# A hand-ordered recommendation kernel: layer work moved forward by up to a tile, a ninth table picked on TensorE in two more blocks, and turns paired with other pieces

## The chip, the cores and the metric

One core of a Trainium2 chip runs the whole kernel. The metric is the device time of one execution in microseconds (us); for this kernel the median of 3 runs. One execution was also profiled, and all trace rows come from that one.

## The reference, cut to what matters

There are 2048 samples, 26 integer features, 26 tables of 128-wide rows, and a dense vector of 128 for each sample.

```
e = stack([tbl_f[ids[:, f]] for f in 0..25], axis=1)     # (2048, 26, 128)
sd = einsum('bfd,bd->bf', e, dense)                      # 26 products with dense
ss = einsum('bfd,bgd->bfg', e, e)                        # products of feature pairs
z = concat([dense, sd, ss[:, iu, ju]], axis=1)           # iu < ju
h = concat([z, dense], axis=1)
h = relu(h @ W_top1 + b_top1)                            # 607 -> 512
h = relu(h @ W_top2 + b_top2)                            # 512 -> 256
y = h @ W_top3                                           # 256 -> 1
```

The tables of features 0, 7, 8, 10, 15, 22 and 23 have 1000 rows, those of 24 and 6 have 1250; these nine are the list HOT. The other tables have 1000 to 125000 rows.

## The kernel before, in words

**Tiles, blocks and groups.** 128 samples are a tile (0 to 15), two tiles a block (0 to 7). The layers run over a group (GROUPS): groups 0 to 6 hold two tiles each, group 7 is tile 14, group 8 tile 15. Group 5 is tiles 10 and 11, group 6 tiles 12 and 13.

**Two ways to fetch a row.** For a feature that isn't picked, GpSimd (POOL) issues one indirect DMA per tile and feature (a gather, L488) into a ring of eight buffers (rows_in), each for up to four features, a "turn group"; dense goes with the first. TensorE turns them by transposes (`turn`, L510) into turn_ps, a single PSUM bank, and ScalarE (ACT) copies them to vecs (L863, L865). A turn waits for its gathers and for the copy of the turn ahead of it. For a picked feature the table lies in SBUF as a high and a low part in chunks of 125 rows. VectorE (DVE) makes one-hot columns from the ids (`hots`, L731; up to four chunks in one instruction, a ring of three), and TensorE multiplies: a `pick` step is two matmuls over 256 columns (L527, L529), one chunk of one table for one block. A table of 1000 rows has 8 steps, one of 1250 has 10. HOT_TABLES says how many of the nine tables are picked in each block. ACT copies the results to picked (L842) and places them in vecs (L880).

**Bursts.** A tile has four bursts. Each begins with `products` (L546), 64 matmul instructions that give the pair products of a quarter of the tile; then comes a list of pieces, from `between(t, i)`. DVE copies the products to gram after the second and fourth burst. Picks of a later block are spread over the bursts by steps_after. Pieces that follow a group's last tile: `rows` (transposes of gram, L563, four fills of up to 8 features, copied to pairs_row by ACT for the first and third fill and by DVE for the second and fourth, L694), `pairs` (transposes of pairs_row, L575, three, copied by DVE, L756), `layer1` (four parts, L590 and L594, relu on ACT L904), `layer2` (two parts, L610, relu L910) and `layer3` (L621, copy L915).

**What orders the work.** Every engine runs its share of one list in program order. All pieces of rows, pairs and layers share two PSUM banks (mlp_ps) in the order of the list (use_at): `take_bank` waits until the piece two ahead of this one has been copied out. `layer2` waits for all four parts of `layer1`, `layer3` for both of `layer2`, `pairs` for the copies of `rows`, `layer1` for those of `pairs`. Up to tile 12 the lists are computed; those of tiles 13, 14 and 15 and the tail stand in `ending()`, where `some(n)` is n picks, `place` is ACT's placing of picked rows, and a, b, c are groups 5, 6 and 7. Products of a tile wait for all its turn copies and placed picks.

Of the kernel before, what the change touches and what calls it, by code (L numbers as in the profile page):

```python
# [52 lines left out]
HOT_TABLES = [8, 8, 9, 8, 9, 8, 9, 8]  # L53
# [15 lines left out]
def dlrm_kernel(nc, dense, ids, id_columns, tables, w1, b1, w2, b2, w3, out):  # L69
# [78 lines left out]
    def mixed(picks, others):  # L148

        out = []  # L150
        for n, piece in enumerate(others):
            out += [piece] + picks[-(-len(picks) * n // len(others)):-(-len(picks) * (n + 1) // len(others))]
        return out if others else list(picks)
# [22 lines left out]
    for g, e in enumerate(g_last[:G - 3]):  # L176

        after[e + 1, 0] += rows_of(g)[:2]
        after[e + 1, 1] += rows_of(g)[2:]
        after[e + 1, 2] += pairs_of(g)[:1]  # L180
        after[e + 1, 3] += pairs_of(g)[1:]

        if g == G - 4:
            break
        layers = layer1_of(g) + layer2_of(g) + layer3_of(g)
        start, end = BURSTS * (e + 2), BURSTS * (g_last[g + 1] + 1) + 2
        for n, part in enumerate(layers):
            after[divmod(start + (end - start) * n // len(layers), BURSTS)].append(part)

# [3 lines left out]
    def last_copied(c):  # L193

        features = [f for f in range(C) if first_pair[f] < (c + 1) * PC]
        on_dve = sum(f in LAST_ON_DVE for f in features)
        return on_dve, len(features) - on_dve

    def ending():
# [14 lines left out]
        rows_b, pairs_b, l1_a, l2_a = rows_of(b), pairs_of(b), layer1_of(a), layer2_of(a)  # L214
# [60 lines left out]
    with ctx:  # L275
# [218 lines left out]
        def _(pe):  # L494
# [493 lines left out]
```

How the kernel before makes its waits and increments, by code:

```python
        def wait_taken(eng, number):  # L365
            eng.wait_ge(bank_taken[number % 2], number // 2 + 1)
# [39 lines left out]
        @block.sync  # L407
# [3 lines left out]
            def load_dense(t):  # L411
                k = group_at[t]
                if k >= E_RING:
                    sp.wait_ge(turned, k - E_RING + 1)
                sp.dma_start(rows_in[:, k % E_RING, 0, :],
                             dense.rearrange("(p t) d -> t p d", t=TILES)[t]).then_inc(dense_landed[t % 2], 16)
# [1 line left out]
            def load_ids(u):  # L418
                if u >= ID_RING:
                    sp.wait_ge(hot_made, hots_to[u - ID_RING + 1])
                m = len(units[u][1])
                sp.dma_start(id_rows[:, u % ID_RING, 0:m * WIDE].rearrange("p (m n) -> p m n", m=m),
                             unit_ids(u).unsqueeze(0).to_broadcast([P, m, WIDE])
                             ).then_inc(id_rows_landed[u % ID_RING], 16)
# [4 lines left out]
            load_ids(1)  # L429
            load_table(sp, 3)
            load_ids(2)
            load_table(sp, 5)
            load_table(sp, 6)
            load_dense(1)
            load_table(sp, 7)
            load_ids(3)
            for i in range(HOT_TABLES[1], NH):
                if room_of[i] in room_of[:i]:
                    sp.wait_ge(table_lo, lows_to[1 + max(k for k in range(i) if room_of[k] == room_of[i])])
                load_table(sp, i)
            load_ids(4)
            sp.dma_start(w1_dense[:, :], w1[0:D, :]).then_inc(weights_landed, 16)
```

## Time and profile before

| | |
|---|---|
| median of 3 runs (us) | 399.36 (398.74 to 401.42) |
| the profiled execution: its time; its span (us) | 398.28; 396.5 |
| TensorE matmul (PE) busy, share of the span | 358.0 us, 90% |
| TensorE weight load (PEld) | 324.5 us, 82% |
| VectorE | 226.0 us, 57% |
| ScalarE | 182.1 us, 46% |
| GpSimd | 267.2 us, 67% |
| mean granted TensorE clock, as a share of full speed | 0.987 |

Busy shares are means over the whole span, and stages differ in what holds them. The span runs from the first instruction of the program to the last one; the execution's time is 1.8 us longer. In a timeline row the first number is the start in us from the span's start, the second the stretch that the row covers, which for matmuls reaches past the start of the next row because matmuls are pipelined; a bracket gives idle time of the engine ahead of the row and what ended it. The distance between two starts is what an instruction costs in a stream.

### The profile page before, as it was taken

To read this page: it belongs to the slowest core of one execution; us is meant where nothing else is said; L and a number is where in the kernel's file an instruction comes from. 1 tells how busy PE (TensorE), PEld (TensorE's weight loads), DVE (VectorE), ACT (ScalarE), POOL (GpSimd) and SP (SyncE) were. 2 spreads that over 40 slices of the span, in tenths; PEclk is the share of its full clock that TensorE was granted. 3 is DMA by queue.
4 is the path that set the end of the run, shared out by engine and by line. 5 is a ranking of instruction groups with operands and counts; after the bars stand their busy time and mean duration, and the time that the engine had idled before them with its cause. 6 is when DMAs were issued, how large, how long until landed. Compare 5 with 4: busy or idle time off the path is not lost.

```text
span 396.5 us, 13967 instructions
## 1 busy us (share of the span) xinstructions
PE 358.0 (90%) x6221; PEld 324.5 (82%) x6221; DVE 226.0 (57%) x323; ACT 182.1 (46%) x507; POOL 267.2 (67%) x290
## 2 busy tenths in 40 slices
PE   0758879996999999999999999999999899998876
PEld 0657869996899999899889989998889778786876
DVE  3899788895856588346634573556445553112040
ACT  3595463445135362355534553555345626435332
POOL 3777777777777777777777777777777777770000
PEclk9999999998999999999999999999999999999699
DMA  7999753434233233333423133233442221110000
GB/s 195 251 249 253 136 124 93 137 86 113 67 91 91 77 94 78 78 87 91 84 81 89 53 90 81 67 86 86 83 88 57 61 57 55 53 56 15 0 3 2
DMA packets 24475, 36.07 MB, mean 91 GB/s; under 512 B 6909, under 2 KB 18173, under 8 KB 24417
## 3 DMA queue, kind: packets, MB, share of 16 engines
q1 hardware_dynamic: 14930, 15.16, 17.9%
q0 software_dynamic: 9024, 18.50, 17.1%
q10 hardware_dynamic: 462, 1.54, 1.4%
q8 instruction: 49, 0.80, 0.8%
q14 instruction: 10, 0.07, 0.1%
HBM read 35.16 MB, written 0.01 MB: 89 GB/s over the span
## 4 chain that ended last, share of the span: by engine, by line
PE 65%; POOL 20%; issue 8%; DMA 3%; ACT 3%; DVE 1%
POOL rows_in L488 20%; PE pick_ps L527 11%; PE pick_ps L529 10%; PE mlp_ps L594 10%; PE gram_ps L546 9%; PE turn_ps L510 7%; PE mlp_ps L610 6%; PE mlp_ps L590 4%; PE mlp_ps L575 3%; DMA rows_in<-tbl,ids_sb 2%; PE mlp_ps L563 2%; DMA ids_sb<-ids 1%; PE mlp_ps L621 1%; ACT pairs_row L694 1%; ACT vecs L865 1%
## 5 line engine op out<-in xcount | busy, mean ns | idle before, releaser
L488 POOL DMA_INDIRECT rows_in<-tbl,ids_sb x282 | 266.4, 945 | 90.0 <-issue 83.5
L731 DVE TENSOR_TENSOR hots<-id_rows,row_of 125x1024 fp32r<-125x1024 int32 (+1 forms) x145 | 167.9, 1178 | 94.4 <-PE pick_ps L529 93.1
L527 PE MATMUL pick_ps<-hots,tab_hi 125*128 125x256 f32 x558 | 160.7, 318 | 17.7 <-DVE hots L731 17.3
L529 PE MATMUL pick_ps<-hots,tab_lo 125*128 125x256 f32 x558 | 142.7, 285 | 0.0
L527 PEld LDWEIGHTS pick_ps<-hots,tab_hi 125*128 125x128 f32 x558 | 107.7, 193 | 21.8 <-issue 18.4
L529 PEld LDWEIGHTS pick_ps<-hots,tab_lo 125*128 125x128 f32 x558 | 108.2, 194 | 0.8
L865 ACT COPY vecs<-turn_ps 128x128 f32<-128x128 f32 (+3 forms) x140 | 61.6, 521 | 53.1 <-PE turn_ps L510 51.8
L510 PE MATMUL turn_ps<-ident,rows_in 128*128 128x128 f32 x298 | 49.5, 286 | 10.4 <-DMA rows_in<-tbl,ids_sb 5.8
L546 PEld LDWEIGHTS gram_ps<-vecs 128*26 128x26 f32 x4096 | 44.0, 103 | 17.1 <-issue 4.4
L546 PE MATMUL gram_ps<-vecs 128*26 128x26 f32 x4096 | 53.4, 191 | 5.0 <-issue 1.8
L594 PE MATMUL mlp_ps<-pairs_col,w_pairs 117*128 117x256 f32 (+1 forms) x192 | 45.2, 372 | 0.0
L510 PEld LDWEIGHTS turn_ps<-ident,rows_in 128*128 128x128 f32 x298 | 32.9, 142 | 13.5 <-DMA rows_in<-tbl,ids_sb 6.2
L594 PEld LDWEIGHTS mlp_ps<-pairs_col,w_pairs 117*128 117x128 f32 x192 | 35.8, 197 | 4.6
L904 ACT ACTIVATE hidden<-mlp_ps,b_sb 128x256 f32<-128x256 f32 (+1 forms) x32 | 14.8, 461 | 49.5 <-PE mlp_ps L594 49.5
L610 PE MATMUL mlp_ps<-hidden,w_sb 128*128 128x256 f32 (+1 forms) x144 | 30.8, 358 | 1.2 <-ACT hidden L923 0.5
L742 DVE COPY gram<-gram_ps 128x416 f32<-128x416 f32 x32 | 18.7, 585 | 22.7 <-PE gram_ps L546 22.6
L694 ACT COPY pairs_row<-mlp_ps 64x104 f32<-64x104 f32 (+20 forms) x128 | 26.2, 205 | 8.0 <-PE mlp_ps L563 6.6
L880 ACT COPY vecs<-picked 128x128 f32<-128x128 f32 (+2 forms) x83 | 29.8, 523 | 0.1
L842 ACT COPY picked<-pick_ps 128x512 f32<-128x512 f32 (+1 forms) x35 | 20.4, 582 | 18.9 <-PE pick_ps L529 18.8
L610 PEld LDWEIGHTS mlp_ps<-hidden,w_sb 128*128 128x128 f32 x144 | 24.0, 190 | 4.1 <-issue 0.7
L694 DVE COPY pairs_row<-mlp_ps 64x72 f32<-64x72 f32 (+9 forms) x80 | 16.3, 204 | 16.2 <-PE mlp_ps L563 15.2
L863 ACT COPY dense_col<-turn_ps 128x128 f32<-128x128 f32 x16 | 4.3, 266 | 36.1 <-PE turn_ps L510 36.1
(54 smaller groups left out, 179.4 us busy)
## 6 DMA issues: line engine op xcount, KB each, us to landing
id_rows<-id_columns SPq DMA_DIRECT2D x32, 256.0 KB
rows_in<-tbl,ids_sb POOLq DMA_INDIRECT x282
rows_in<-dense SPq DMA_DIRECT2D x16, 64.0 KB
vecs<-tbl SPq DMA_DIRECT2D x2, 448.0 KB
w_pairs<-W_top SPq DMA_DIRECT2D x3, 234.0 KB
w_pairs<-tbl SPq DMA_DIRECT2D x1, 560.0 KB
hidden<-tbl SPq DMA_DIRECT2D x1, 560.0 KB
w_sb<-W_top SPq DMA_DIRECT2D x1, 512.0 KB
```

What stands on the lines that cost most here:

```text
L488: nc.gpsimd.indirect_dma_start(rows_in[:, k % E_RING, i, :], None, tables[f], bass.IndirectOffsetOnAxis(ap=ids_sb[:, t * F + f:t * F + f + ...
L510: mm = nc.tensor.transpose(turn_ps[:, i * P:(i + 1) * P], rows_in[:, k % E_RING, i, :], ident[:, :])
L527: nc.tensor.matmul(out, tab_hi[0:KR, chunk_at[i] + c, :], hots[0:KR, a % HOT_RING, k, :], start=(c == 0), stop=False)
L529: mm = nc.tensor.matmul(out, tab_lo[0:KR, chunk_at[i] + c, :], hots[0:KR, a % HOT_RING, k, :], start=False, stop=(c == chunks[i] - 1))
L546: mm = nc.tensor.matmul(gram_ps[h][QUAD * j:QUAD * j + C, q * C:(q + 1) * C], flat[:, s * V + 1:(s + 1) * V], flat[:, s * V:s * V + C], st ...
L594: mm = nc.tensor.matmul(mlp_ps[b][:, 0:n], w1_pairs[0:PC, c, m * P:(m + 1) * P], pairs_col[0:PC, c, 0:GROUPS[g], :, :].rearrange("p k j q ...
L610: mm = nc.tensor.matmul(mlp_ps[b][:, 0:n], w2_sb[:, k, m * P:(m + 1) * P], h1[:, k, hid(g):hid(g) + n], start=(k == 0), stop=(k == M1 - 1))
L694: op = copy(pairs_row[0:w, :, first_pair[f]:first_pair[f] + C - f], src[:, :, f:C])
L731: nc.vector.tensor_tensor(hots[0:KR, a % HOT_RING, 0:w, :], id_rows[0:KR, u % ID_RING, at:at + WIDE].unsqueeze(1).to_broadcast([KR, w, WIDE]),
L842: nc.scalar.copy(picked[:, n % PICK_RING, a:b + 1:max(1, b - a), :], pick_ps[u % 2][:, 0:len(pair) * WIDE].rearrange("p (m n) -> p m n", n ...
L865: op = nc.scalar.copy(slot[:, :, pos:pos + n], turn_ps[:, i * P:(i + n) * P].rearrange("p (v s) -> p s v", v=n))
L880: op = nc.scalar.copy(slot_vecs(t)[:, :, pos:pos + m], picked[:, n % PICK_RING, at:at + m, k * P:(k + 1) * P].rearrange("p v s -> p s v"))
```

## The change

1. HOT_TABLES: the ninth table (feature 6) is also picked in blocks 3 and 5 (tiles 6, 7, 10, 11). It has then 20 pick steps more, and the four tiles have one gather and one transpose fewer each (17 gathers instead of 18).
2. `between`: a burst's turns and other pieces are no longer strung in one list with picks behind each. The first turn and the first piece stand together, with picks behind the two.
3. Group 4's layers end one burst earlier. All of group 5's `rows`, `pairs` and `layer1` stand in tile 12 (`layer1` stood in tile 13's last burst), its `layer2` in tile 13's first bursts. The last bursts of tiles 13 and 14 are reordered: `layer1` of group 6 begins in tile 13, `layer2` of group 6 opens the last burst of tile 14.
4. `pairs` waits for each fill of `rows` only at the first chunk that needs it.

```diff
-HOT_TABLES = [8, 8, 9, 8, 9, 8, 9, 8]
+HOT_TABLES = [8, 8, 9, 9, 9, 9, 9, 8]
...
-        for n, piece in enumerate(others):
-            out += [piece] + picks[...]
+        for n, pieces in enumerate(others):
+            out += pieces + picks[...]
...
-    for g, e in enumerate(g_last[:G - 3]):
+    for g, e in enumerate(g_last[:G - 4]):
...
-        if g == G - 4:
-            break
         layers = layer1_of(g) + layer2_of(g) + layer3_of(g)
-        start, end = BURSTS * (e + 2), BURSTS * (g_last[g + 1] + 1) + 2
+        start, end = BURSTS * (e + 2), BURSTS * (g_last[g + 1] + 1) + (2 if g < G - 5 else 1)
...
+    after[LAST - 3, 0] += rows_of(G - 4)
+    after[LAST - 3, 1] += pairs_of(G - 4)
+    after[LAST - 3, 2] += layer1_of(G - 4)[:2]
+    after[LAST - 3, 3] += layer1_of(G - 4)[2:]
...
-        out = {(LAST - 2, i): some(2) for i in range(BURSTS - 1)}
+        out = {(LAST - 2, i): some(1) + l2_a[i:i + 1] + some(1) for i in range(BURSTS - 1)}
         early = placed(0)
-        x = place(LAST - 1, early) + some(1) + l1_a[:1] + rows_b[:1] + some(1) + l1_a[1:2] + rows_b[1:2]
-        x += turn(LAST - 1, 0) + l1_a[2:3] + rows_b[2:3] + some(1) + l1_a[3:] + rows_b[3:] + turn(LAST - 1, 1) + some(2)
-        x += l2_a[:1] + pairs_b[:1] + some(2) + turn(LAST - 1, 2) + l2_a[1:] + pairs_b[1:2] + some(2)
-        x += turn(LAST - 1, 3) + layer3_of(a) + left[taken[0]:] + pairs_b[2:]
+        x = place(LAST - 1, early) + some(1) + layer3_of(a) + rows_b[:1] + some(2) + rows_b[1:2] + turn(LAST - 1, 0) + some(1)
+        x += pairs_b[:1] + some(1) + rows_b[2:3] + turn(LAST - 1, 1) + some(2) + pairs_b[1:2] + some(1) + rows_b[3:]
+        x += turn(LAST - 1, 2) + left[taken[0]:]
         taken[0] = len(left)
-        x += place(LAST - 1, placed(len(early))) + turn(LAST - 1, 4)
+        x += place(LAST - 1, placed(len(early))) + pairs_b[2:] + turn(LAST - 1, 3) + l1_b[:2] + turn(LAST - 1, 4)
         out[LAST - 2, BURSTS - 1] = x
-        out[LAST - 1, 0] = place(LAST, ...) + l1_b[:1]
-        out[LAST - 1, 1] = l1_b[1:2]
-        out[LAST - 1, 2] = l1_b[2:3]
-        x = turn(LAST, 0) + l1_b[3:] + rows_c[:1] + l2_b[:1] + rows_c[1:2] + l2_b[1:] + rows_c[2:3] + turn(LAST, 1)
-        x += layer3_of(b) + rows_c[3:] + turn(LAST, 2) + pairs_c + l1_c[:1] + turn(LAST, 3) + l1_c[1:3] + turn(LAST, 4)
+        out[LAST - 1, 0] = place(LAST, ...) + l1_b[2:3]
+        out[LAST - 1, 1] = l1_b[3:]
+        out[LAST - 1, 2] = []
+        x = l2_b[:1] + rows_c[:1] + turn(LAST, 0) + l2_b[1:] + rows_c[1:2] + pairs_c[:1] + turn(LAST, 1)
+        x += layer3_of(b) + rows_c[2:3] + pairs_c[1:2] + rows_c[3:] + turn(LAST, 2) + pairs_c[2:] + l1_c[:1]
+        x += turn(LAST, 3) + l1_c[1:3] + turn(LAST, 4)
...
-        return mixed(picks, mixed(after[t, i], turns))
+        pieces = after[t, i]
+        return mixed(picks, [turns[n:n + 1] + pieces[n:n + 1] for n in range(max(len(turns), len(pieces)))])
...
-                if c == 0:
-                    wait_taken(pe, use_at["rows", g, FILLS[-1]])
-                    wait_taken(pe, use_at["rows", g, FILLS[-2]])
+                for fill in FILLS:
+                    if c == min(k for k in range(CH) if last_copied(k)[2] >= fill[0]):
+                        wait_taken(pe, use_at["rows", g, fill])
```

## Rows read from the trace of the kernel before

**Rows 1.** Timeline of GpSimd: start us, us, engine line op, count, idle before.
```profile
309.65 0.94 POOL L488 DMA_INDIRECT rows_in<-tbl,ids_sb  x1 [0.30 <-issue]
...
357.09 0.94 POOL L488 DMA_INDIRECT rows_in<-tbl,ids_sb  x1 [0.30 <-issue]
```

**Rows 2.** Waits of the whole span: engine line waited for, us in total, times, longest.
```profile
PE turn_ps L510 <- DMA rows_in<-tbl,ids_sb: 5.8, 4, 3.6
...
POOL rows_in L488 <- PE turn_ps L510: 2.1, 7, 0.3
...
PE turn_ps L510 <- ACT vecs L865: 1.9, 4, 0.6
```

**Rows 3.** Timeline of TensorE, the turns that waited for gathers.
```profile
290.93 0.66 PE L510 MATMUL turn_ps<-ident,rows_in 128*128 128x128 f32 x4 [0.29 <-DMA rows_in<-tbl,ids_sb]
...
296.20 0.44 PE L510 MATMUL turn_ps<-ident,rows_in 128*128 128x128 f32 x2 [0.56 <-DMA rows_in<-tbl,ids_sb]
...
312.14 0.66 PE L510 MATMUL turn_ps<-ident,rows_in 128*128 128x128 f32 x4 [1.38 <-DMA rows_in<-tbl,ids_sb]
```

**Rows 4.** Timeline of TensorE, one pick step and the next amid picks.
```profile
343.69 0.28 PE L527 MATMUL pick_ps<-hots,tab_hi 125*128 125x256 f32 x1
...
343.93 0.28 PE L527 MATMUL pick_ps<-hots,tab_hi 125*128 125x256 f32 x1
```

**Rows 5.** Timeline of TensorE, a layer between picks and a turn between picks.
```profile
286.65 0.60 PE L590 MATMUL mlp_ps<-dense_col,w_dense 128*128 128x256 f32 x2
...
288.20 0.47 PE L527 MATMUL pick_ps<-hots,tab_hi 125*128 125x256 f32 x1
288.50 0.28 PE L529 MATMUL pick_ps<-hots,tab_lo 125*128 125x256 f32 x1
...
288.87 0.60 PE L510 MATMUL turn_ps<-ident,rows_in 128*128 128x128 f32 x4
289.22 0.36 PE L527 MATMUL pick_ps<-hots,tab_hi 125*128 125x256 f32 x1
289.42 0.28 PE L529 MATMUL pick_ps<-hots,tab_lo 125*128 125x256 f32 x1
```

**Rows 6.** Timeline of TensorE, a turn directly ahead of a layer.
```profile
329.80 0.60 PE L510 MATMUL turn_ps<-ident,rows_in 128*128 128x128 f32 x4
330.24 0.60 PE L590 MATMUL mlp_ps<-dense_col,w_dense 128*128 128x256 f32 x2
...
331.97 0.60 PE L563 MATMUL mlp_ps<-ident,gram 128*128 128x128 f32 x4
```

**Rows 7.** Timeline of ScalarE: a relu, a fill of rows, a turn's copy.
```profile
326.88 0.47 ACT L904 ACTIVATE hidden<-mlp_ps,b_sb 128x256 f32<-128x256 f32 x1 [2.76 <-PE mlp_ps L594]
327.32 1.94 ACT L694 COPY pairs_row<-mlp_ps 64x104 f32<-64x104 f32 x8
...
330.65 0.80 ACT L865 COPY vecs<-turn_ps 128x128 f32<-128x128 f32 x2
```

**Rows 8.** Timeline of TensorE, marks of the last bursts of tiles 13 and 14.
```profile
346.89 0.73 PE L546 MATMUL gram_ps<-vecs 128*26 128x26 f32 x64 [0.82 <-ACT vecs L865]
...
355.58 0.66 PE L510 MATMUL turn_ps<-ident,rows_in 128*128 128x128 f32 x4
...
369.50 0.77 PE L590 MATMUL mlp_ps<-dense_col,w_dense 128*128 128x128 f32 x2 [0.43 <-DVE pairs_col L756]
...
375.84 1.26 PE L546 MATMUL gram_ps<-vecs 128*26 128x26 f32 x128 [0.82 <-ACT vecs L865]
```

**Rows 9.** Windows: stretch, us, busy by engine, granted TensorE clock, DMA share, GB/s.
```profile
96.00:99.00 3.00, 2.08 (x10) 2.08 (x11) 0.00 (x0) 0.67 (x1) 2.26 (x3) 0.64 0.68 137
...
364.00:367.00 3.00, 2.11 (x15) 1.70 (x15) 0.31 (x2) 2.11 (x10) 0.00 (x0) 0.92 0.00 0
367.00:370.00 3.00, 2.57 (x13) 2.46 (x13) 0.88 (x3) 0.27 (x1) 0.00 (x0) 0.50 0.00 0
370.00:373.00 3.00, 3.00 (x16) 3.00 (x15) 0.00 (x0) 0.93 (x2) 0.00 (x0) 0.50 0.00 0
```

More of the change, by code:

```diff
@@ L150, in mixed @@
         out = []
-        for n, piece in enumerate(others):
-            out += [piece] + picks[-(-len(picks) * n // len(others)):-(-len(picks) * (n + 1) // len(others))]
+        for n, pieces in enumerate(others):
+            out += pieces + picks[-(-len(picks) * n // len(others)):-(-len(picks) * (n + 1) // len(others))]
         return out if others else list(picks)
@@ L196, in last_copied @@
         on_dve = sum(f in LAST_ON_DVE for f in features)
-        return on_dve, len(features) - on_dve
+        return on_dve, len(features) - on_dve, features[-1]
     def ending():
@@ L213, in ending @@
         a, b, c = G - 4, G - 3, G - 2
-        rows_b, pairs_b, l1_a, l2_a = rows_of(b), pairs_of(b), layer1_of(a), layer2_of(a)
+        rows_b, pairs_b, l2_a = rows_of(b), pairs_of(b), layer2_of(a)
         rows_c, pairs_c, l1_b, l2_b = rows_of(c), pairs_of(c), layer1_of(b), layer2_of(b)
@@ L218, in ending @@
         place = lambda t, which: [("place", t, which)]
-        out = {(LAST - 2, i): some(2) for i in range(BURSTS - 1)}
+        out = {(LAST - 2, i): some(1) + l2_a[i:i + 1] + some(1) for i in range(BURSTS - 1)}
         early = placed(0)
-        x = place(LAST - 1, early) + some(1) + l1_a[:1] + rows_b[:1] + some(1) + l1_a[1:2] + rows_b[1:2]
-        x += turn(LAST - 1, 0) + l1_a[2:3] + rows_b[2:3] + some(1) + l1_a[3:] + rows_b[3:] + turn(LAST - 1, 1) + some(2)
-        x += l2_a[:1] + pairs_b[:1] + some(2) + turn(LAST - 1, 2) + l2_a[1:] + pairs_b[1:2] + some(2)
-        x += turn(LAST - 1, 3) + layer3_of(a) + left[taken[0]:] + pairs_b[2:]
+        x = place(LAST - 1, early) + some(1) + layer3_of(a) + rows_b[:1] + some(2) + rows_b[1:2] + turn(LAST - 1, 0) + some(1)
+        x += pairs_b[:1] + some(1) + rows_b[2:3] + turn(LAST - 1, 1) + some(2) + pairs_b[1:2] + some(1) + rows_b[3:]
+        x += turn(LAST - 1, 2) + left[taken[0]:]
         taken[0] = len(left)
-        x += place(LAST - 1, placed(len(early))) + turn(LAST - 1, 4)
+        x += place(LAST - 1, placed(len(early))) + pairs_b[2:] + turn(LAST - 1, 3) + l1_b[:2] + turn(LAST - 1, 4)
         out[LAST - 2, BURSTS - 1] = x
-        out[LAST - 1, 0] = place(LAST, range(UNITS - units_to[BLOCKS - 1])) + l1_b[:1]
-        out[LAST - 1, 1] = l1_b[1:2]
-        out[LAST - 1, 2] = l1_b[2:3]
-        x = turn(LAST, 0) + l1_b[3:] + rows_c[:1] + l2_b[:1] + rows_c[1:2] + l2_b[1:] + rows_c[2:3] + turn(LAST, 1)
-        x += layer3_of(b) + rows_c[3:] + turn(LAST, 2) + pairs_c + l1_c[:1] + turn(LAST, 3) + l1_c[1:3] + turn(LAST, 4)
+        out[LAST - 1, 0] = place(LAST, range(UNITS - units_to[BLOCKS - 1])) + l1_b[2:3]
+        out[LAST - 1, 1] = l1_b[3:]
[3 more added lines that the diff above has]
+        x += turn(LAST, 3) + l1_c[1:3] + turn(LAST, 4)
         out[LAST - 1, BURSTS - 1] = x
         g = G - 1
-        for i in range(BURSTS):
-            out[LAST, i] = []
-        out[LAST, 1] = l1_c[3:]
+        out[LAST, 0], out[LAST, 1], out[LAST, 2], out[LAST, 3] = [], l1_c[3:], [], []
         tail = [("wide1", g, 0), ("last_rows", g, 0), ("last_rows", g, 1), ("last_copy", g, 0), ("last_copy", g, 1)]
@@ L655, in last_pairs @@
             def last_pairs(g, c):
-                on_dve, on_act = last_copied(c)
+                on_dve, on_act, _ = last_copied(c)
                 pe.wait_ge(last_rows_dve, on_dve)
```

## The prediction, made before the changed kernel was run

> **What bounds the kernel now.** I read four views: the chain of waits, the timelines of GpSimd and TensorE, the list of waits, and windows with the granted clock. GpSimd issues a gather every 1.25 us (39 issues from 309.65 to 357.09, 38 steps) [rows 1]. It loses 2.1 us in all to TensorE [rows 2], so its end is set by the number of gathers alone, and each one dropped brings all later ones forward by 1.25 us. TensorE has almost no gaps from 97 us on. Its turns wait four times for gathers, 5.8 us together [rows 2]: 3.6 us near 97 us, and 0.29, 0.56 and 1.38 us at 290.93, 296.20 and 312.14 us [rows 3]. The last of them releases the fourth turn of tile 13, whose gather was issued at 309.65 us and landed 2.5 us later [rows 1, 3]. So the two engines are level there: in the middle TensorE trails the gathers, catches up by 290 us and brushes against them until 312. After that it falls behind again: the last gather is issued at 357.09 us [rows 1], while the last products begin at 375.84 us [rows 8]. From 312 us on the end is TensorE's own work plus its waits for copies by ACT and DVE. The kernel is bound by TensorE over nearly its whole length, with some 2.2 us that faster gathers could give back.
>
> **The ninth table in two more blocks.** Four gathers fewer: by tile 13 they are 4 x 1.25 = 5.0 us earlier. The last GpSimd issue starts near 352 us. On TensorE 20 steps are added; a step costs 0.24 us (343.69 to 343.93) [rows 4], so +4.8 us. Four transposes leave, at a quarter of a turn of four (288.87 to 289.22 [rows 5]) each: -0.4 us. All three late gather waits go, -2.2 us, since TensorE gets there later and the data earlier; what is late next is TensorE itself. The early 3.6 us wait stays: it ends before the first tile that loses a gather. VectorE makes six more one-hot groups and two more id loads go on SyncE's queue; VectorE is 57% busy over the span and I cost both at nothing, as long as its ring of three stays ahead of runs of up to 14 picks. The Trainium skill, page "TensorE: Matmul & The Clock Gate", section "Back-to-back issue gap", gives 256/2.4 + 2.5 = 109 ns for such a matmul: the 40 would then cost 4.4 us and the sum would be 0.4 us lower. The row shows 120 ns apiece, so it decides.
>
> **Turn and piece together.** In my count of the lists from tile 3 to tile 13, 51 runs of picks directly follow a turn before and 8 after; 43 joints go. A pick behind a turn costs 0.08 us extra (its second matmul starts 0.20 us after the first, 289.22 to 289.42, instead of 0.12) [rows 5]. That would be -3.4 us, the one bound. But a turn ahead of a layer takes 0.44 us (329.80 to 330.24) [rows 6] where it takes 0.35 ahead of a pick [rows 5]; and the layer itself costs the same 1.73 us either way: 1.73 behind a turn (330.24 to 331.97 [rows 6]), and between picks 1.55 plus 0.18 on the pick behind it (288.20 to 288.50, against 0.12) [rows 5]. So a turn with a layer saves nothing, and that is most of them, about 30; it could even cost 0.05 each, +1.5 us, the other bound. What is left are turns with rows or pairs and the shorter lists of tiles 12 and 13. I take -1.5 us for all joints. The wider gap between the third and fourth turn of a tile takes away the three short waits for the copy of the turn before (two for ACT of 0.6 us together, part of the 1.9 us [rows 2], and one of 0.26 that the trace calls issue): -0.9 us.
>
> **Tile 12.** All four fills of rows now stand in its first burst with one pick between them. The third fill needs the bank of the first, which ACT copies in 1.94 us [rows 7] plus 0.2 us latency, and TensorE gets there 1.2 us after it (a turn-like 0.36 and a pick twice). That is a wait of 1.0 us, with the fourth behind DVE's copy I say +1.2 us (bounds 0 to 2.5). Turns, picks and products queue behind it. The per-fill waits of pairs cost nothing and here save nothing: the bank rule stands in the way first.
>
> **The last burst of tile 13.** It loses 4 layer1 and 2 layer2 parts, which move ahead of it and now lie among picks, and gains two layer1 parts of group 6. What covered the copies was just that layer work. Walking down the new list with the durations of rows 7: pairs 0 waits 0.4 us for the first fill, the third turn 0.5 us for the second turn's copy (which stands behind the third fill on ACT), the first layer1 0.6 us for DVE's copy of the last pairs, and the products of tile 14 again 0.8 us and more for the last turn's copy, which now stands behind a relu of 0.47 us. Together 2.9 us against 0.9 before: +2.0 us (bounds 0 to +4). Two layer1 parts leave the spaces between products, where they cost 0.2 us more than elsewhere: -0.4.
>
> **The last burst of tile 14.** From the turn at 355.58 to the products at 375.84 are 20.3 us [rows 8], of which 1.7 are a layer1 part that moves away. In the new list layer2 starts at once; both parts pass with no wait, because a fill of rows and a turn lie between them. Then ACT is the chain: the fill's copy (1.9), the turn's copy (1.0), the relu (0.5), on which the first pairs waits 1.1 us. With the later waits for banks I come to 11.6 us up to the first layer1 of group 7, against 13.9 before (355.58 to 369.50) less 1.7: I take -0.5 us (bounds -2.5 to +1.5). From there to the products I leave 6.3 us (369.50 to 375.84) [rows 8]: this stretch ran at half the granted clock, 1.2 instead of 2.4 GHz, from 367 to 373 us [rows 9], after some 4 us of transposes, tiny layer3 matmuls and waits. The new list has the same kind of stretch, longer if anything, so I let the clock fall again. Behind the products nothing changes: 20.6 us to the end.
>
> **Sum.** 4.8 - 0.4 - 2.2 - 1.5 - 0.9 + 1.2 + 2.0 - 0.4 - 0.5 = +2.1 us. The profiled execution took 398.28 us, 1.1 below the median of the three runs. It would become 400.4, and the median 399.36 + 2.1, say **401.4 us**. About 1% (4 us) is what a measurement of this kernel can tell from no change, so this is "same" leaning slow.
>
> **Rivals.**
> - *The clock falls in tile 13's last burst too* (slower). After its products the new list has in some 8 us only 8 of the big pick steps (1.9 us of work), a layer3 and otherwise transposes and waits; that looks like the stretch ahead of the fall at 367 us, where TensorE was busy 2.1 of 3 us [rows 9]. Against it: the page's clock line stands at 9 through the whole middle, and picks are more work than transposes. The price is that of the known fall: pairs 0.8 instead of 0.45 us, a layer1 part 1.84 instead of 0.9, two more parts and a turn 0.5 each longer, 3 us in all. That gives 404.4 us. [...] Chance 0.2. The Trainium skill, page "TensorE: Matmul & The Clock Gate", section "A second HAM failure mode: psum-queue depth-cycling", says that waits between groups of matmuls that cycle through PSUM banks can make the clock swing between its two levels; this list, with two banks, is of that kind, and by that rule the fall would come.
> - *The end runs at full clock and short* (faster or same). If the second layer2 part and the picks' absence are not enough to bring the clock down, the last stretch is 2.3 us shorter; if joints of turn and layer are free as well, another 1.9 us goes. That is 397.2 us. Against it: nothing but transposes and layer3 lies between layer2 and the first layer1 in either list. Chance 0.15.
> - *The early DMA wait moves.* The 3.6 us wait near 97 us, and the lowered clock behind it (0.64 in 96 to 99 us, with the DMA engines 0.68 busy [rows 9]), came from a gather that landed late while id loads ran. Three picks more by then shift SyncE's loads, which wait for VectorE. If it goes, TensorE keeps all 4.5 us, as it is never stopped by gathers afterwards: 396.9 us. With the rival before it: 394.6 or less, over 1% faster. Chance 0.1; it may as well grow, which I count to the slow side.
> - *The forecast*: TensorE bound throughout, 399.5 to 403.4 us. Chance 0.55.
>
> **Range and chances.** 8 in 10: from 396.5 (an early wait gone, or the short end) to 405 us (the clock falls, or tiles 12 and 13 at their upper bounds). Likeliest case alone: 399.5 to 403.4. Faster by over 1% (below 395.4) needs two favourable cases together or joints near their bound with one: 0.12. Slower by over 1% (above 403.4): the clock case and the upper ends of the waits, 0.22. Within: 0.66.
>
> **What would show it.** GpSimd's last issue at about 352 us; no turn waiting for a gather after 100 us; the products of tile 9 some 4.3 us later than before; a wait of about 1 us at the third fill of rows in tile 12; the products of tile 14 starting about 352.9 us instead of 346.9 with two layer1 parts more behind them; the clock at 0.5 around 370 us for some 6 us; and 20.6 us from the last tile's first products to the end. The forecast is wrong if runs of picks turn out to wait for VectorE, or if a joint of turn and layer has a price other than none.

## The result and the profile after

The changed kernel took 400.29 us (median of 20 runs, 398.37 to 405.50) against 398.35 us for the kernel before (20 runs): a ratio of 1.0059, 95% interval 1.0032 to 1.0085. It is 0.6% slower, some 2.3 us, where +2.1 us was forecast. Its profiled execution took 403.95 us, among the slowest of its 20, with a span of 402.2 us; it must not be read against the 396.5 us of before as it stands. The two spans differ by 5.7 us, most of it where the forecast expected nothing, so the stretches are taken one by one. Executions more than 1.5% above the fastest of their kernel are left out of every ratio here, but not out of the medians.

GpSimd and the turns, timelines of the changed kernel (its lines are two higher from L488 on), for [rows 1, 3]:

```profile
305.06 0.94 POOL L490 DMA_INDIRECT rows_in<-tbl,ids_sb  x1 [0.30 <-issue]
...
352.49 0.94 POOL L490 DMA_INDIRECT rows_in<-tbl,ids_sb  x1 [0.30 <-issue]
```

```profile
290.88 0.66 PE L512 MATMUL turn_ps<-ident,rows_in 128*128 128x128 f32 x4
...
313.58 0.66 PE L512 MATMUL turn_ps<-ident,rows_in 128*128 128x128 f32 x4
```

The last gather is issued 4.6 us earlier than before, and the turns of tiles 12 and 13 no longer wait for gathers: the fourth turn of tile 13 starts 8.5 us after its gather, where it stood and waited before. No turn of the whole execution waits for a gather; the list of waits of TensorE, for [rows 2], has ACT and DVE in the place of the DMA:

```profile
PE pick_ps L529 <- DVE hots L733: 17.1, 6, 10.8
PE mlp_ps L565 <- ACT pairs_row L696: 2.0, 2, 1.1
PE gram_ps L548 <- ACT vecs L867: 1.7, 2, 0.9
...
PE turn_ps L512 <- ACT vecs L867: 1.2, 2, 0.6
PE pick_ps L641 <- DVE pairs_col L782: 1.0, 1, 1.0
PE turn_ps L512 <- issue: 1.0, 1, 1.0
PE mlp_ps L577 <- ACT hidden L912: 1.0, 1, 1.0
```

The waits that the new lists make, in the timeline of TensorE (tile 12, then the last bursts of tiles 13 and 14, then the tail):

```profile
306.13 0.66 PE L565 MATMUL mlp_ps<-ident,gram 128*128 128x128 f32 x4 [1.10 <-ACT pairs_row L696]
...
337.45 0.59 PE L577 MATMUL mlp_ps<-ident,pairs_row 64*117 64x64 f32 x4 [0.52 <-ACT pairs_row L696]
...
341.81 0.63 PE L512 MATMUL turn_ps<-ident,rows_in 128*128 128x128 f32 x4 [0.54 <-ACT vecs L867]
...
350.35 0.73 PE L548 MATMUL gram_ps<-vecs 128*26 128x26 f32 x64 [0.85 <-ACT vecs L867]
...
362.49 0.56 PE L577 MATMUL mlp_ps<-ident,pairs_row 32*117 32x32 f32 x4 [0.98 <-ACT hidden L912]
...
366.28 0.42 PE L565 MATMUL mlp_ps<-ident,gram 128*64 128x128 f32 x1 [0.94 <-ACT pairs_row L696]
...
368.90 0.77 PE L592 MATMUL mlp_ps<-dense_col,w_dense 128*128 128x128 f32 x2 [0.43 <-issue]
...
375.40 1.27 PE L548 MATMUL gram_ps<-vecs 128*26 128x26 f32 x128 [0.82 <-ACT vecs L867]
...
385.33 1.16 PE L641 MATMUL pick_ps<-pairs_col,w_pairs 117*128 117x128 f32 x8 [1.04 <-DVE pairs_col L782]
```

And the marks of the middle, first the kernel before, then the changed one (the products of tile 3 and of tile 11 begin):

```profile
108.07 0.31 PE L546 MATMUL gram_ps<-vecs 128*26 128x26 f32 x17
...
277.93 0.25 PE L546 MATMUL gram_ps<-vecs 128*26 128x26 f32 x8
```

```profile
106.03 0.35 PE L548 MATMUL gram_ps<-vecs 128*26 128x26 f32 x22
...
278.27 0.23 PE L548 MATMUL gram_ps<-vecs 128*26 128x26 f32 x4
```

| stretch, first products of | before, us | after, us | difference |
|---|---|---|---|
| start to tile 3 | 108.1 | 106.0 | -2.0 |
| tile 3 to 11 | 169.9 | 172.2 | +2.4 |
| tile 11 to 14 (two layer1 parts, 3.5 us, more after) | 69.0 | 72.1 | +3.1 |
| tile 14 to 15 (the same two fewer) | 28.9 | 25.1 | -3.9 |
| tile 15 to the end | 20.7 | 26.8 | +6.1 |

From tile 3 to tile 15, where all of the change lies but three pick steps ahead of it, the profiles differ by +1.6 us; with those three steps (0.7 us) it is +2.3. The rest of the 5.7 us between the spans comes from a start 2.0 us shorter (a wait of 3.6 us for a late gather is missing) and from an end 6.1 us longer, in code that nobody changed. Windows with the granted clock show that end, before and after, for [rows 9] (columns as there):

```profile
382.00:385.00 3.00, 2.43 (x22) 2.18 (x20) 2.22 (x11) 2.27 (x11) 0.00 (x0) 1.00 0.00 0
385.00:388.00 3.00, 2.69 (x24) 2.46 (x23) 0.82 (x4) 1.03 (x5) 0.00 (x0) 1.00 0.02 5
388.00:391.00 3.00, 2.73 (x23) 2.50 (x22) 0.52 (x2) 0.58 (x3) 0.00 (x0) 1.00 0.00 0
```

```profile
367.00:370.00 3.00, 2.57 (x12) 2.14 (x11) 0.35 (x2) 0.65 (x1) 0.00 (x0) 0.50 0.00 0
370.00:373.00 3.00, 3.00 (x16) 3.00 (x16) 0.00 (x0) 1.02 (x2) 0.00 (x0) 0.50 0.02 5
...
382.00:385.00 3.00, 2.29 (x21) 2.06 (x19) 2.56 (x13) 2.62 (x14) 0.00 (x0) 1.00 0.01 3
385.00:388.00 3.00, 2.67 (x17) 2.44 (x18) 0.48 (x2) 0.56 (x3) 0.00 (x0) 0.79 0.00 0
388.00:391.00 3.00, 3.00 (x15) 2.94 (x15) 0.29 (x1) 0.30 (x1) 0.00 (x0) 0.50 0.00 0
391.00:394.00 3.00, 2.45 (x12) 2.19 (x11) 0.59 (x2) 0.75 (x3) 0.00 (x0) 0.50 0.00 0
```

The fall near 367 us is in both kernels. A second one, from 386.7 to 397 us, at 1.2 instead of 2.4 GHz, is in the changed kernel's profile alone.

### The profile page after: what moved, and what is told of

Its sections match the earlier page's. It is cut to its first block, busy times and chain, and to the rows that moved or that the text cites. A ratio compares the mean times of both kernels' runs of the same rounds, so it can differ in the third digit from the quotient of the medians.

```text
span 402.2 us, 14075 instructions
## 1 busy us (share of the span) xinstructions
PE 367.7 (91%) x6257; PEld 334.9 (83%) x6257; DVE 229.9 (57%) x329; ACT 183.7 (46%) x517; POOL 263.7 (66%) x286
## 4 chain that ended last, share of the span: by engine, by line
PE 83%; DVE 5%; ACT 4%; DMA 3%; issue 2%; SPq 1%; DVEq 0%
PE pick_ps L529 17%; PE pick_ps L531 15%; PE gram_ps L548 12%; PE mlp_ps L596 10%; PE turn_ps L512 9%; PE mlp_ps L612 7%; PE mlp_ps L592 4%; DMA vecs<-tbl 3%; PE mlp_ps L577 3%; PE mlp_ps L565 3%; DVE hots L733 2%; DVE tab_lo L721 2%; PE mlp_ps L623 2%; ACT pairs_row L696 2%; PE pick_ps L641 1%
## 5 line engine op out<-in xcount | busy, mean ns | idle before, releaser
L490 POOL DMA_INDIRECT rows_in<-tbl,ids_sb x278 | 262.8, 945 | 89.0 <-issue 82.0
L733 DVE TENSOR_TENSOR hots<-id_rows,row_of 125x1024 fp32r<-125x1024 int32 (+1 forms) x151 | 172.0, 1173 | 97.7 <-PE pick_ps L531 96.5
L531 PE MATMUL pick_ps<-hots,tab_lo 125*128 125x256 f32 x578 | 147.2, 287 | 0.0
L529 PEld LDWEIGHTS pick_ps<-hots,tab_hi 125*128 125x128 f32 x578 | 112.7, 195 | 23.4 <-issue 17.8
L531 PEld LDWEIGHTS pick_ps<-hots,tab_lo 125*128 125x128 f32 x578 | 113.2, 196 | 0.9
L548 PE MATMUL gram_ps<-vecs 128*26 128x26 f32 x4096 | 52.5, 191 | 4.5 <-ACT vecs L867 1.7
L612 PE MATMUL mlp_ps<-hidden,w_sb 128*128 128x256 f32 (+1 forms) x144 | 32.8, 377 | 0.5 <-ACT hidden L925 0.5
L844 ACT COPY picked<-pick_ps 128x512 f32<-128x512 f32 (+1 forms) x37 | 20.7, 559 | 23.9 <-PE pick_ps L531 23.3
L612 PEld LDWEIGHTS mlp_ps<-hidden,w_sb 128*128 128x128 f32 x144 | 25.8, 208 | 3.2 <-issue 0.8
```

Source lines behind the costliest of these rows:

```text
L490: nc.gpsimd.indirect_dma_start(rows_in[:, k % E_RING, i, :], None, tables[f], bass.IndirectOffsetOnAxis(ap=ids_sb[:, t * F + f:t * F + f + ...
L529: nc.tensor.matmul(out, tab_hi[0:KR, chunk_at[i] + c, :], hots[0:KR, a % HOT_RING, k, :], start=(c == 0), stop=False)
L531: mm = nc.tensor.matmul(out, tab_lo[0:KR, chunk_at[i] + c, :], hots[0:KR, a % HOT_RING, k, :], start=False, stop=(c == chunks[i] - 1))
L548: mm = nc.tensor.matmul(gram_ps[h][QUAD * j:QUAD * j + C, q * C:(q + 1) * C], flat[:, s * V + 1:(s + 1) * V], flat[:, s * V:s * V + C], st ...
L612: mm = nc.tensor.matmul(mlp_ps[b][:, 0:n], w2_sb[:, k, m * P:(m + 1) * P], h1[:, k, hid(g):hid(g) + n], start=(k == 0), stop=(k == M1 - 1))
L733: nc.vector.tensor_tensor(hots[0:KR, a % HOT_RING, 0:w, :], id_rows[0:KR, u % ID_RING, at:at + WIDE].unsqueeze(1).to_broadcast([KR, w, WIDE]),
```

## The experiments

The theory behind the first experiments: TensorE sets the time from tile 3 on once the ninth tables are in; they cost their picks, the pairing wins back waits, the moves of layers cost waits. The rivals: the gathers are the bound, or the moves are what costs, or the moves gain. All ratios are to the kernel before run beside it on the same chip; its median was 398.3 to 398.7 us. Edits 3 and 4 of the change were only run together; below, "the moves" means both.

**The tables alone** (5 rounds): the edit on the kernel before.

```diff
-HOT_TABLES = [8, 8, 9, 8, 9, 8, 9, 8]
+HOT_TABLES = [8, 8, 9, 9, 9, 9, 9, 8]
```

> The kernel before with the ninth table picked in blocks 3 and 5 and nothing else. My theory: TensorE becomes the bound through tile 13, 20 steps cost 4.8 us, four transposes less give 0.4 back, and the three gather waits of 2.2 us go: +2.2 us against the kernel before, no turn waiting for a gather after 100 us. Rival (the gathers were the bound, the table pays for itself): -1 us or better.

Measured 401.26 us, ratio 1.0073 (1.0031 to 1.0115), +2.9 us for +2.2 expected. In its profile the products of tile 10 begin 4.1 us later than before, those of tile 13 1.8 us later: the picks, then the gather waits given back. No turn waits for a gather after 100 us; there are two such waits ahead of it:

```profile
77.06 0.55 PE L510 MATMUL turn_ps<-ident,rows_in 128*128 128x128 f32 x3 [0.20 <-DMA rows_in<-tbl,ids_sb]
96.54 1.11 PE L510 MATMUL turn_ps<-ident,rows_in 128*128 128x128 f32 x4 [4.08 <-DMA rows_in<-tbl,ids_sb]
```

By the ratio, the rival (the table pays for itself) is out. The trace does not show the +2.9 us, though: its execution took 399.07 us, one of the two fastest of eight, and tile 3 to 15 takes 267.4 us in it, against 267.8 in the kernel before.

**The pairing alone** (5 rounds): only edit 2 on the kernel before.

```diff
-        return mixed(picks, mixed(after[t, i], turns))
+        pieces = after[t, i]
+        return mixed(picks, [turns[n:n + 1] + pieces[n:n + 1] for n in range(max(len(turns), len(pieces)))])
```

> The kernel before with only the pairing of turn and piece ahead of the picks. My theory: what it saves up to tile 12 (0.9 us of waits for ACT, 0 to 1.5 us of switches) is given back as a longer wait for gathers in tiles 12 and 13, since these set the time there: 0 us against the kernel before, within 0.5, with the gather waits near 290 to 312 us grown to 3 us or more. Rival (joints are worth their switches in full): -2 us or better.

Measured 401.42 us, ratio 1.0084 (1.0054 to 1.0114): a miss, since it is slower and not level. That it gains nothing where gathers set the time was right. But the waits that came were not those expected: in tiles 12 and 13 they are 0.32, 0.46 and 1.45 us, as before, and a new one of 2.0 us stands at the fourth turn of tile 9 (started at 228.24 us). The last gather of that turn was issued at 222.69 us, with an id load at 222.92 us. The clock fell twice in the middle, behind that wait and behind the one in tile 13; the windows of the first:

```profile
225.00:228.00 3.00, 1.24 (x69) 1.00 (x68) 1.92 (x4) 2.93 (x12) 2.20 (x3) 1.00 0.69 127
228.00:231.00 3.00, 2.76 (x13) 2.44 (x14) 0.75 (x2) 0.67 (x2) 2.39 (x3) 0.62 0.24 66
231.00:234.00 3.00, 3.00 (x75) 2.74 (x73) 2.79 (x3) 0.59 (x1) 2.09 (x4) 0.50 0.15 44
```

**The moves alone** (5 rounds): the changed kernel with the tables of before.

```diff
-HOT_TABLES = [8, 8, 9, 9, 9, 9, 9, 8]
+HOT_TABLES = [8, 8, 9, 8, 9, 8, 9, 8]
```

> The changed kernel with the list of tables of before: all moves and joints, no ninth table more. My theory: without the table TensorE reaches tiles 12 and 13 4.4 us earlier, the gathers come 5 us later, so turns of tiles 12 and 13 wait for gathers 3 to 4.5 us in all; the fourth turn of tile 13 starts near 312 us instead of 313.6, and the end comes 1.4 us before the changed kernel's, about +0.9 us against the kernel before. Rival (the moves are what costs): +2 us or more, the same as the changed kernel. Rival (the moves gain and the table costs): -2 us against the kernel before.

Measured 408.37 us, ratio 1.0141 (1.0080 to 1.0202). The times spread from 401.00 to 413.54 us: the ratio rests on the three lowest of six, and the profiled execution (410.04 us) is not one of them. A plain miss, and my working had a mistake: I looked for the wait at the fourth turn of tile 13, but it comes at the fourth turn of tile 12, ahead of the moved parts of layer1, so nothing that waits there is won back by tile 13. And the wait was longer than the distance explains (the timelines of GpSimd, TensorE and SyncE of this kernel):

```profile
288.31 0.94 POOL L490 DMA_INDIRECT rows_in<-tbl,ids_sb  x1 [0.30 <-issue]
```

```profile
294.03 1.11 PE L512 MATMUL turn_ps<-ident,rows_in 128*128 128x128 f32 x4 [4.74 <-DMA rows_in<-tbl,ids_sb]
```

```profile
288.66 0.38 SPq L424 DMA_DIRECT2D id_rows<-id_columns  x1
```

The gather landed 5.7 us after its issue, not 2.5 [rows 1, 3]. The clock was low from 292 to 299 us.

**The changed kernel without the pairing** (5 rounds): the old stringing of turns, pieces and picks, all else as changed.

```diff
-        pieces = after[t, i]
-        return mixed(picks, [turns[n:n + 1] + pieces[n:n + 1] for n in range(max(len(turns), len(pieces)))])
+        return mixed(picks, [[x] for x in mixed(after[t, i], [[x] for x in turns])])
```

> The changed kernel with the old way of stringing turns and pieces, each with picks behind it. My theory: TensorE is the bound here, so what the pairing saves shows in full: 0.9 us of waits and about 1 us of switches more, some +2 us against the changed kernel, +4.3 against the kernel before. Rival (a turn with a layer saves nothing and costs 0.05 us each): +0.3 us or less against the changed kernel.

Measured 403.74 us, ratio 1.0120 (1.0086 to 1.0154), +4.8 us; by the ratios 2.4 us above the changed kernel (give or take 1.7), as expected. Its profile has three waits of 0.15 to 0.39 us, 0.9 us together, at the fourth turns of tiles 7, 9 and 11, which the changed kernel lacks, and a late gather near 97 us. But from the products of tile 3 to those of tile 14 it takes only 0.6 us more than the changed kernel (244.9 against 244.3): these two traces show the waits won back and none of the 1 us of switches. Where the rest of the 2.4 us lies, no trace shows.

**The moves alone, with small id loads** (5 rounds). It leaves out the ids of 96 of 128 partitions, so most one-hots are made from old ones.

```diff
-                sp.dma_start(id_rows[:, u % ID_RING, 0:m * WIDE]...,
-                             unit_ids(u).unsqueeze(0).to_broadcast([P, m, WIDE])
+                w = P if u < ID_RING else QUAD
+                sp.dma_start(id_rows[0:w, u % ID_RING, 0:m * WIDE]...,
+                             unit_ids(u).unsqueeze(0).to_broadcast([w, m, WIDE])
```

> The same as the moves without the ninth tables, with each id load from the fourth on written to 32 partitions instead of 128, so a quarter of its bytes; the one-hots of the other chunks are then made from old ids, which leaves out part of the computation but no instruction. In the profile of the kernel with the moves alone the fourth turn of tile 12 waited 4.7 us: its last gather, issued at 288.31 us, landed 5.7 us later, where others take 2.5, and an id load had been issued at 288.7 us. My theory: id loads hold up the gathers issued beside them by some 3.2 us, and a TensorE that follows the gathers closely pays for it, with the clock falling in the gap. Then this one has no gather landing later than 4 us, the wait at that turn is 1.5 us or less, and the time is 4 to 7 us below the moves alone, about 402 us. Rival (the gathers are late for a reason of their own, such as rows in HBM): same as the moves alone, 407 to 408 us.

Measured 406.72 us, ratio 1.0185 (1.0124 to 1.0246): by time no gain is shown. In the profile the waits for gathers are 5.3 us in four places instead of 6.2 in three; the longest is 2.2 instead of 4.7 us, and the clock did not fall at 292 but at 271 us. The shorter wait fits an id load that has a part in the lateness, but it is one execution of each kernel, and these vary; what remains is that TensorE is simply ahead of the gathers there. How much of the 3.2 us is the load's stays open.

**Tables and pairing, old order of tiles 11 to 14** (5 rounds): both edits on the kernel before, the second as in the pairing alone.

```diff
-HOT_TABLES = [8, 8, 9, 8, 9, 8, 9, 8]
+HOT_TABLES = [8, 8, 9, 9, 9, 9, 9, 8]
```

> The kernel before with the ninth table in blocks 3 and 5 and the pairing of turns, but with the old order of tiles 11 to 14. My theory: TensorE is the bound and trails the gathers by 6 us or more, so the pairing gives its 2.3 us here, as it did between the changed kernel and the one without pairing; against 2.9 us that the tables cost: +0.6 us against the kernel before, and 1.7 us less than the changed kernel, so that the moves of layers are what costs. Rival (the moves gain): above the changed kernel, +2.5 us or more.

Measured 401.33 us, ratio 1.0049 (1.0011 to 1.0088). Against the tables alone (1.0073) the pairing gives some 1 us, not 2.3; against the changed kernel (1.0059) the moves cost some 0.4 us, not 1.7. The intervals overlap, so neither step is shown by itself: the moves may cost up to 2.3 us or gain up to 1.5. The profiles say more about the moves. From the products of tile 3 to those of tile 15 this kernel takes 267.5 us, the changed one 269.4 and 269.1 (below): +1.6 to +1.9 us, near the +2.3 that the forecast has for them (1.2 + 2.0 - 0.4 - 0.5). For the pairing, with the changed kernel without it (1.0120), the ratios say 1 to 2.4 us where TensorE is the bound.

**The same with one table more instead of two** (5 rounds).

```diff
-HOT_TABLES = [8, 8, 9, 8, 9, 8, 9, 8]
+HOT_TABLES = [8, 8, 9, 9, 9, 8, 9, 8]
```

> As the kernel before it in this list, with the ninth table added in block 3 alone. TensorE has 10 steps fewer (2.2 us less work), the gathers of tiles 8 on are 2.5 us earlier than in the kernel before instead of 5. My theory: there is still room of 3 us between gathers and turns in tiles 12 and 13, so late gathers are mostly covered: -1.0 us against the kernel before. Rival (room of 3 us is too little for gathers held up by id loads): +1 us or more, with waits for gathers of 1 us or more after tile 9.

Measured 398.50 us, ratio 0.9984 (0.9939 to 1.0030): level with the kernel before, neither theory nor rival in full. The profile has gather waits of 1.17, 0.28 and 0.27 us in tiles 12 and 13, and the fall of the clock in the tail (384 to 394 us): the old order has it too.

**Full-sized matmuls into the waits, kernel before** (5 rounds). They multiply a table chunk by an old one-hot into unused columns; nothing reads them.

```diff
+            def warm(n, _):
+                for k in range(n):
+                    for tab in (tab_hi, tab_lo):
+                        nc.tensor.matmul(row_bank[:, WIDE:2 * WIDE], tab[0:KR, 0, :], hots[0:KR, 0, 0, :],
+                                         start=True, stop=True)
...
-        x += layer3_of(b) + rows_c[3:] + turn(LAST, 2) + pairs_c + l1_c[:1] + turn(LAST, 3) + l1_c[1:3] + turn(LAST, 4)
+        x += layer3_of(b) + [("warm", 2, 0)] + rows_c[3:] + [("warm", 3, 0)] + turn(LAST, 2) + pairs_c + [("warm", 2, 0)] + l1_c[:1] + turn(LAST, 3) + l1_c[1:3] + turn(LAST, 4)
...
-        tail += l2_c[:1] + [("last_pairs", g, 0), ("last_pairs", g, 1), ("wide1", g, 1)] + l2_c[1:]
+        tail += l2_c[:1] + [("last_pairs", g, 0), ("last_pairs", g, 1), ("warm", 2, 0), ("wide1", g, 1)] + l2_c[1:]
...
-        row_of = ctx.enter_context(nc.psum_tensor("row_of", [P, sum(kinds)], F32))
+        row_bank = ctx.enter_context(nc.psum_tensor("row_of", [P, BANK], F32))
+        row_of = row_bank[:, 0:sum(kinds)]
```

> The kernel before with 18 full-sized matmuls into unused PSUM columns put where TensorE waits near the end: 14 in the last burst of tile 14 around the fills and pairs of group 7, 4 ahead of the tail's second wide part. Their own cost where nothing hides it: 18 x 0.12 = 2.2 us and switches of 0.1 to 0.2 each, of which 1.3 us fall into waits. My theory: the clock fell at 366 us because that stretch held only transposes and tiny matmuls, and these keep it up: no low clock from 362 us to the end, -3 us from the slow stretch, +1.5 for the matmuls, -1.5 us in all. Rival (the waits bring the clock down whatever is between): low clock as before and +2 us.

Measured 399.94 us, ratio 1.0046 (1.0006 to 1.0087). In the stretch itself it did what was expected: the clock stays at 1.00 from 361 to 376 us (0.50 before [rows 9]), and from the first layer2 of group 6 to the products of tile 15 it takes 14.5 us (358.36 to 372.87) instead of 17.3 (358.53 to 375.84). Then TensorE idles 1.10 and 2.32 us by "issue" and the clock falls after all:

```profile
380.04 0.42 PE L632 MATMUL pick_ps<-zeros 1*128 1x256 bf16 x2 [2.32 <-issue]
380.39 2.07 PE L637 MATMUL pick_ps<-dense_col,w_dense 128*128 128x128 f32 x8
```

From the products of tile 15 to the end it takes 24.3 us instead of 20.7. So the gain of 2.8 us was shown and given back in that execution; over the runs the kernel is slower.

**The same in the changed kernel** (5 rounds), 14 matmuls among the rows and pairs of group 7 and 6 ahead of the second wide part.

```diff
-        x += layer3_of(b) + rows_c[2:3] + pairs_c[1:2] + rows_c[3:] + turn(LAST, 2) + pairs_c[2:] + l1_c[:1]
+        x += layer3_of(b) + rows_c[2:3] + [("warm", 2, 0)] + pairs_c[1:2] + [("warm", 3, 0)] + rows_c[3:] + turn(LAST, 2) + pairs_c[2:] + [("warm", 2, 0)] + l1_c[:1]
```

> The changed kernel with 20 full-sized matmuls into unused PSUM columns: 14 in the last burst of tile 14 among the pairs of group 7, 6 ahead of the tail's second wide part. My theory: in this kernel's one profile the clock was low from 366 to 373 and from 387 to 397 us, in stretches of transposes and waits; the same matmuls kept it up in the first stretch of the kernel before. Here they keep it up in both where both would come: in the profile no low clock from 362 us to the end except after a wait for instructions, the products of tile 15 begin 2 to 3 us earlier than 375.4, and the median is 1.5 us below the changed kernel's, about 399. Rival (the fall in the tail has nothing to do with what TensorE does there): it stays in the tail and the median is the changed kernel's or above.

Measured 399.82 us, ratio 1.0005 (0.9969 to 1.0042), 2.2 us under the changed kernel by the ratios (4.3 us under its second set, 1.0114, which ran beside it). The tail's fall is gone (1.00 from 376 to 397 us); the first one came all the same, at 366.9 us: TensorE had just waited 0.98 us for ACT, and the extra matmuls lie behind that wait. Half of the theory held, and the rival (the tail's fall has nothing to do with TensorE's work) lost in this profile.

**The same with one table more, pairing and the old order** (5 rounds): the extra matmuls stand as in the kernel before above, 14 in the last burst of tile 14, and in the tail 6 instead of 4, on the kernel of one table more.

```diff
-        tail += l2_c[:1] + [("last_pairs", g, 0), ("last_pairs", g, 1), ("wide1", g, 1)] + l2_c[1:]
+        tail += l2_c[:1] + [("last_pairs", g, 0), ("last_pairs", g, 1), ("warm", 3, 0), ("wide1", g, 1)] + l2_c[1:]
```

> Pairing of turns, the ninth table in block 3 alone, the old order of tiles 11 to 14, and the same 20 matmuls. That kernel without them was level with the kernel before (0.9984). My theory: -1.5 us more from the clock, so 397 us, 0.4 to 0.5% below the kernel before. Rival (what the matmuls give in the last burst of tile 14 is lost to longer waits for instructions and a fall in the tail, as in the kernel before with 18 of them, which came out 0.46% slower): +1.5 us against the kernel before.

Measured 393.69 us, ratio 0.9885 (0.9845 to 0.9924): 1.15% below the kernel before, more than both kernels and more than I expected. Against the same kernel without the 20 matmuls (0.9984) the ratio is 1.0% lower. In the two profiles the stretch from layer2 to the products of tile 15 takes 14.5 instead of 17.3 us, and from there to the end 20.5 instead of 25.4; the only low clock between 60 us and its last matmul, which ends near 390 us, is that near 97 us:

```profile
364.00:367.00 3.00, 3.00 (x26) 2.71 (x25) 1.19 (x5) 1.02 (x4) 0.00 (x0) 1.00 0.00 0
367.00:370.00 3.00, 3.00 (x29) 3.00 (x29) 0.00 (x0) 1.40 (x3) 0.00 (x0) 1.00 0.03 5
...
379.00:382.00 3.00, 2.86 (x23) 2.50 (x23) 2.06 (x10) 2.12 (x11) 0.00 (x0) 1.00 0.02 5
382.00:385.00 3.00, 3.00 (x28) 2.84 (x26) 0.29 (x1) 0.37 (x1) 0.00 (x0) 1.00 0.00 0
```

Its six runs lie within 2.7 us (393.20 to 395.94) with a mean clock of 0.99; the twelve of the same kernel without the extra matmuls lie within 6.2 us with 0.976, the twenty of the changed kernel within 7.1 us with 0.976. So the higher clock is not one lucky profile: the lowest of the six (0.987) is the highest of the twelve.

**Both kernels once more**, the changed one in 5 rounds, the kernel before for one look.

> The changed kernel once more, for a second profile and more times. My theory: the end of the first profile (26.8 us from the first products of tile 15 to the end, against 20.6 before) is a matter of how the clock falls in that execution, not of the change, whose code there is the same: here the stretch is 20.6 to 24 us, and the part from the products of tile 3 to those of tile 15 is again within 0.7 us of 269.4. Rival (the new order brings the fall in the tail every time): 26 us or more again. The ratio stays between 1.003 and 1.009.

> The kernel before once more, for a second profile. The wait of 3.6 us near 97 us is there or not (I say even chances), and from the products of tile 3 to those of tile 15 it takes 267.8 us, within 0.7, unless another gather lands late while TensorE follows closely.

The changed kernel: 404.34 us, ratio 1.0114 (1.0064 to 1.0164), higher than the 1.009 that I allowed; its interval overlaps the first. Products of tile 3 to those of tile 15 take 269.1 us (269.4 the first time), as expected. The end takes 26.1 us, with the clock at 0.50 from 388.6 to 399 us: here the rival was right and my theory wrong. The kernel before: from tile 3 to 15 271.4 us instead of 267.8, its end 20.4 us. Up to tile 11 it is 5.6 us longer (175.4 against 169.9), with one gather in it, issued at 269.74 us beside an id load at 270.19, that landed after 6.0 us (GpSimd, SyncE, TensorE):

```profile
269.74 0.94 POOL L488 DMA_INDIRECT rows_in<-tbl,ids_sb  x1 [0.30 <-issue]
```

```profile
270.19 0.38 SPq L422 DMA_DIRECT2D id_rows<-id_columns  x1
```

```profile
275.79 0.55 PE L510 MATMUL turn_ps<-ident,rows_in 128*128 128x128 f32 x3 [3.52 <-DMA rows_in<-tbl,ids_sb]
```

The clock fell behind it, from 277 to 283 us. Up to tile 14 it then gains 2.1 us back (66.9 against 69.0), since the three waits for gathers of tiles 12 and 13 are not in this execution.

## Why the prediction came out, and where its steps missed

- **The bound.** Right: both engines level up to 312 us, TensorE alone after the change. The tables alone and the changed kernel show it. No pick waits for VectorE after 56 us in the changed kernel.
- **Ninth table.** 4.8 - 0.4 - 2.2 us stood up, as near as one profile tells: the middle grows by 2.4 us from tile 3 to 11, where 17 of the 20 steps (4.1) less 0.4 and 0.9 make 2.8. The products of tile 9 began 1.0 us later than before, not 4.3; 2.8 of the 3.3 us are the shorter start. What I left out is that the room between gather and turn also covers late gathers. The kernel before pays for one now and then (0.9 to 3.6 us near 97 us, 3.5 us in tile 11 in its second profile); the changed kernel, whose turns all stand at least 7.0 us behind their gathers' issue from tile 5 on in the first profile (they land 2.5 us behind it), did not after 100 us in that one, nor in the second.
- **The early wait "stays".** Wrong as said: 3.6 and 0.9 us in the two profiles of before, none and 2.4 in those of after. It differs between executions of the same code; the third rival let it move too, but because of the change.
- **Pairing, -1.5 us of switches.** The term is mis-sized by the traces, though the ratios would allow it. In the changed kernel's trace a turn between products and a layer takes 0.49 us (205.53 to 206.02), between products and picks 0.41 before: exactly the 0.08 us that a pick behind it cost. With pairs it is 0.59, again what the pick's leaving and entering cost. So the rows leave next to nothing of the 1.5 (an estimate), and the two profiles with and without pairing differ by less than the 0.9 us of waits for the turn ahead, which did go.
- **Tile 12.** The third fill waits 1.10 us, 1.0 was worked out; the fourth hardly waits. Taken +1.2, measured +1.1.
- **Last burst of tile 13.** The waits of 0.4, 0.5 and 0.8 us were found as 0.52, 0.54 and 0.85; the 0.6 us ahead of layer1 is missing. The four named make 2.3 us, not the 2.9 that the prediction takes. Measured are 1.9 us against 0.8 before, so +1.1 us instead of +2.0. This and the pairing err in opposite directions and cancel, which is why the products of tile 14 came only 0.2 us from where the sum puts them (350.35 against 352.9 less the 2.8 us by which tile 3 began earlier than in the sum).
- **Last burst of tile 14.** The wait of 1.1 us for ACT at the first pairs is there (0.98), and the clock falls again at 366 us; +0.1 us instead of -0.5.
- **"Behind the products nothing changes: 20.6 us."** Wrong in both profiles of the changed kernel (26.8 and 26.1). The fall in the tail is in all five profiles of kernels with the new order and no extra matmuls, and in one of six with the old order. What carries it there is not settled: the code from the products of tile 15 on is the same. A wait of 1.0 us at the second wide part stands ahead of the fall in all six; it is also in two of the five without a fall, and the other three wait 0.3 us there or not at all. Nor does the fall come in each execution of the changed kernel: runs of 398.9 and 399.2 us have a mean clock of 0.987, the profiled one 0.964. And the new order is not needed for it. A mean clock of 0.965 or less is in 6 of the 26 runs of the changed kernel, but also in 5 of the 24 of the two kernels with ninth tables, pairing and the old order; in the 60 runs of the kernel before whose clock is on record the lowest is 0.970. The means (0.976 and 0.971 in the two sets of the changed kernel, 0.978 before) lie so close that over many runs the fall weighs less than the profiles suggest.
- **The first rival**, a fall in tile 13's last burst, never came: no profile of the new order shows a low clock between 300 and 365 us. The Trainium skill, page "TensorE: Matmul & The Clock Gate", section "A second HAM failure mode: psum-queue depth-cycling", lets waits between groups of matmuls that cycle through PSUM banks swing the clock, and would have had it there; the trace disagrees for that burst (1.00 in its windows). The tail's fall would fit it, but no run shows that it is the cause. By the Trainium skill, page "TensorE: Matmul & The Clock Gate", section "Back-to-back issue gap", the sum would have been 0.4 us lower; the pick step was again 0.24 us (299.93 to 300.17).

The sum was near the measured difference by luck in part, because two misses cancelled and because a cost that it lacks (the tail's fall) and a gain that it lacks (late gathers covered) pull against each other.

## What to carry to other kernels

When two engines run level, taking work from one also buys room, and room may have a worth that one profile does not show: look for transfers that land late in some executions and ask which turn would have stood there. A few wasted full-sized matmuls in the waits of a stretch made of transposes and small products can win back more than they cost (2.8 us net of 14 matmuls in one stretch here), but it can be lost again: 18 to 20 of them gave +0.5%, -0.5% and -1.0% (from ratios with intervals of 0.4% each way) in three neighbours of this kernel. In the changed kernel, where the first fall came all the same, they lay behind the wait; that this is the reason was not tried. And costs of switching between kinds of matmul have to be counted on both sides of each joint before a joint is called cheaper. One profile of each kernel could not place a difference of 2 us here: two executions of the same code differed by 3.6 us between tile 3 and tile 15.

## What the runs showed of the hardware that I had not expected

- Gathers usually land 2.5 us after their issue. Four that a turn waited for landed after 5.5 to 6.0 us, each issued within 0.5 us of an id load (256 KB): 91.14 to 96.92 in the kernel before, 269.74 to 275.79 in its second profile, 222.69 to 228.24 in the pairing alone and 288.31 to 294.03 in the moves alone. With id loads of 64 KB the longest wait was 2.2 instead of 4.7 us, in one execution of each.
- Waits of 2.0, 3.5 and 4.7 us for such gathers took TensorE's clock to 1.2 GHz for some 6 to 7 us, from the end of the wait or from within it (0.50 in 231 to 234 us of the pairing alone), so that the wait costs more than its own length. A wait of 2.2 us near 292 us in the kernel with small id loads did not: the clock stayed at 1.00 to 300 us.
- Waits that the trace calls "issue" move from kernel to kernel among TensorE's small instructions near the end: 2.3 us in one place with 36 more TensorE instructions, and 1.4 and 1.7 us a little further on in the moves alone and with small id loads, which have none of these. In the kernel before there is none at these places. What they depend on is open.
